# Attention inside a fused transformer layer: the order of scores, fill work and weighted sums on TensorE, one step or two steps at a time

## The diff under test

TensorE's loop takes two steps at a time. ScalarE's loop keeps its single steps, but the copy of a finished O unit now stands ahead of the copy of the denominators.

```diff
-            for it in range(NIT):
+            for it in range(0, NIT, 2):
                 if it < NST:
                     scores(it)
-                for (n, i, npart) in pl.at[it]:
+                    scores(it + 1)
+                for (n, i, npart) in pl.at[it] + pl.at[it + 1]:
                     unit_part(n, i, npart)
                 if it >= 2:
                     weighted(it - 2)
+                    weighted(it - 1)
@@ ScalarE, in each step, after the exponentials
+                for n in pl.end[it] if it < NIT else []:
+                    if U[n][0] == "O":
+                        ...
+                        e.copy(at_[o % 2][:, half * 512:(half + 1) * 512], PB[6 + n % 2][:, :]
+                               ).then_inc(s_f[n % 2], 1)
                 for g in range(NG):
                     ...
                     if f + kn + 1 == it:
                         e.wait_ge(s_pv, f + kn)
                         ...
                         e.activation(den[:, :], PB[5][:, :], fn).then_inc(s_dn, 1)
                         ...
-                for n in pl.end[it] if it < NIT else []:
-                    ... (the same lines, at their old place)
```

More of the change, by code:

```diff
@@ L868, in _ @@
                         r.then_inc(s_ex, 1)
+                for n in pl.end[it] if it < NIT else []:
+                    if U[n][0] == "O":
+                        o, half = U[n][1], U[n][2]
+                        e.wait_ge(s_fu, n + 1)
+                        if o >= 2 and half == 0:
+                            e.wait_ge(s_us[o % 2], 16 * (o // 2))
+                            e.wait_ge(s_z, o - 1)
+                        e.copy(at_[o % 2][:, half * 512:(half + 1) * 512], PB[6 + n % 2][:, :]
+                               ).then_inc(s_f[n % 2], 1)
                 for g in range(NG):
```

## What the kernel has to compute

```python
def layer(x):                       # x: (8, 2048, 1024) float32
    x = x + layernorm(attention(layernorm(x)))
    x = x + layernorm(ffn(layernorm(x)))
    return x

def attention(x):                   # 16 heads of 64, causal
    q, k, v = split(x @ Wq), split(x @ Wk), split(x @ Wv)
    s = q @ k.T / sqrt(64) + slope[h] * (arange(T) - (2048 - 1))
    return merge(softmax(mask(s)) @ v) @ Wo

def ffn(x):                         # 8 experts, the best 2 of each token
    z = layernorm(x) * g + b
    w = normalized_top2(softmax(z @ rW + rb))
    out = sum_e w[e] * (gelu(z @ W1[e] + b1[e]) @ W2[e] + b2[e])
    return x + out
```

## Baseline

| what | value |
|---|---|
| time, median of 3 runs | 1445.08 us |
| profiled execution: its own time | 1449.37 us |
| profiled execution: span of the slowest core | 1447.6 us |
| TensorE busy, share of the span | 1223.7 us, 85% |
| ScalarE busy | 603.0 us, 42% |
| VectorE busy | 582.2 us, 40% |
| attention's exponentials (L866) | x896, 316.0 us busy, 45.3 to 626.6 us |

### Its profile

How to read it: one execution, slowest core, us unless ns; L and a number is a source line. 1 busy time by engine, 2 the same in 40 slices (tenths; PEclk the granted TensorE clock), 3 DMA queues, 4 the chain that set the end, 5 groups by cost and what they waited for, 6 DMA issues and landing times.

```text
span 1447.6 us, 26383 instructions; the slowest of 8 cores (1426.8 to 1447.6 us)
## 1 busy us (share of the span) xinstructions
PE 1223.7 (85%) x8163; PEld 626.6 (43%) x8163; DVE 582.2 (40%) x1319; ACT 603.0 (42%) x1601; POOL 335.8 (23%) x345
## 2 busy tenths in 40 slices
PE   2949999898998989871599999999999999999900
PEld 1313323322232323331466666666666666666500
DVE  4355676666553564564321212121212121212138
ACT  1214656665668777871222332223222322332227
POOL 2000000111111111102533434343434253331200
PEclk9969999989999999995699999999999999999955
DMA  9763564665567999999626745839669962899998
GB/s 174 134 134 59 103 131 89 132 133 111 110 120 117 138 172 137 174 195 227 159 60 127 211 72 89 262 46 222 159 104 273 235 105 45 131 225 234 212 287 306
DMA packets 68033, 222.81 MB, mean 154 GB/s; under 512 B 16528, under 2 KB 19712, under 8 KB 62592
## 3 DMA queue, kind: packets, MB, share of 16 engines
q0 software_dynamic: 48960, 154.84, 59.0%
q1 hardware_dynamic: 18944, 66.30, 13.8%
HBM read 434.72 MB, written 85.97 MB: 360 GB/s over the span
## 4 chain that ended last, share of the span: by engine, by line
PE 69%; DMA 14%; DVE 7%; DVEq 4%; issue 4%; ACT 2%; SPq 0%; POOL 0%; ACTq 0%; POOLq 0%
PE pb L820 21%; PE pb L807 20%; PE pb L625 7%; PE pb L681 5%; PE pb L708 5%; DMA W2b<-w2b,idx 3%; PE pb L634 3%; PE pb L644 3%; DMA xr<-x 3%; PE pb L713 3%; DVEq L967 2%; DMA xt<-x 2%; DMA at<-x 2%; DMA accd<-at 1%; PE pb L790 1%
## 5 line engine op out<-in xcount | busy, mean ns | idle before, releaser
L866 ACT ACTIVATE slab<-pb 128x512 bf16<-128x512 f32 (+3 forms) x896 | 316.0, 475 | 192.9 <-PE pb L681 189.5
L948 ACT ACTIVATE hT<-pb,b1p 128x256 bf16<-128x256 f32 x352 | 165.9, 473 | 472.1 <-PE pb L807 468.9
L807 PE MATMUL pb<-zTa,W1a 128*128 128x256 bf16 x1536 | 172.8, 273 | 3.5 <-DVE zTa L1283 2.3
L820 PE MATMUL pb<-W2a,hT 128*128 128x512 bf16 x768 | 167.7, 379 | 0.0
L807 PE MATMUL pb<-zTb,W1b 128*128 128x256 bf16 x1408 | 157.1, 272 | 2.1 <-ACT hT L948 2.1
L807 PEld LDWEIGHTS pb<-zTa,W1a 128*128 128x128 bf16 x1536 | 139.6, 97 | 37.2 <-issue 6.0
L820 PE MATMUL pb<-W2b,hT 128*128 128x512 bf16 x704 | 153.7, 379 | 0.4 <-DMA W2b<-w2b,idx 0.4
L708 PE MATMUL pb<-slab,VS 128*64 128x512 bf16 (+3 forms) x640 | 125.9, 378 | 31.3 <-DVE slab L1129 29.3
L807 PEld LDWEIGHTS pb<-zTb,W1b 128*128 128x128 bf16 x1408 | 127.3, 97 | 32.4 <-issue 4.3
L490 POOL DMA_DIRECT2D w2b<-w x56 | 32.5, 581 | 432.5 <-PE pb L681 432.3
L713 PE MATMUL pb<-slab,FS 128*64 128x512 bf16 (+3 forms) x640 | 118.7, 359 | 0.0
(11 more groups left out here) (235 smaller groups left out, 1377.0 us busy)
## 6 DMA issues: line engine op xcount, KB each, us to landing
w2b<-w POOLq DMA_DIRECT2D x56, 512.0 KB
x1f<-x1d SPq DMA_DIRECT2D x4, 2048.0 KB, 34.9
accf<-accd SPq DMA_DIRECT2D x8, 1024.0 KB, 16.0
y<-accf SPq DMA_DIRECT2D x16, 512.0 KB, 7.1
xt<-x SPq DMA_DIRECT2D x14, 512.0 KB, 10.6
x1d<-xt SPq DMA_DIRECT2D x14, 512.0 KB, 10.6
xr<-x SPq DMA_DIRECT2D x13, 512.0 KB, 6.4
accd<-at SPq DMA_DIRECT2D x12, 512.0 KB, 8.1
```

The lines of the kernel that those rows point to most:

```text
L807: r = e.matmul(PB[4 + fc % 2][:, 0:256], W1s[h][:, w0:w0 + 128], zT[h][:, cc * 256:(cc + 1) * 256], start=(cc == 0), stop=(cc == 7))
L820: r = e.matmul(PB[2 * i + hs][:, :], hT[:, fc * 256 + i * 128:fc * 256 + i * 128 + 128], W2s[h][:, fc * 1024 + hs * 512:fc * 1024 + hs * 5 ...
L866: r = e.activation(slab[it % 4][:, hp * 512 + a0:hp * 512 + a1], PB[2 * (it % 2) + hp][:, a0:a1], AF.Exp, bias=float(bias), scale=0.125)
L948: e.activation(hT[:, fc * 256:(fc + 1) * 256], PB[4 + fc % 2][:, 0:256], AF.Gelu, bias=b1[:, 16 * p + fc:16 * p + fc + 1], scale=1.0).then ...
```

## Forecast, written ahead of the run

TensorE was taken to set the pace through most of attention, with ScalarE close behind. Savings of 25 us, less 4 us for ScalarE, plus 2 us in the last block, made 23 us off: 1422 us, range 1404 to 1441 us.

## Timing with the edit

The edit cost 0.7% of the run time.

The changed kernel takes 1455.98 us (median of 7 runs, 1451.71 to 1462.51) against 1446.09 us for the kernel before in the same set of runs. The ratio is 1.007, with a 95% interval of 1.0047 to 1.0094: slower by 0.7%. The prediction had been 1422 us. A few executions fall in a slower state of the chip, whatever the kernel (one run of the kernel before took 1571.01 us), and the ratios leave them out.

What follows compares the result with a forecast made beforehand.

Steps and rivals of the forecast that it cites:

- 4 us lost to ScalarE's pace: First three query blocks: ScalarE, at 1.21 us plus output copies against 1.27 us a step, takes about 4 us off the saving.
- The step that failed: Pairs of steps: exponentials must end before the next pair's second scores, but first scores keep ScalarE fed; little cost expected.
- The saving on array changes: Attention steps: three half-array/full-array changes per two steps instead of six, 0.10 us each; 25 us over 192 steps.
- The waits for masks: Attention: they shrink, since a weighted sum follows its scores at a greater distance; no size given.
- The last block: Last query block, 128 steps, half without fill and near ScalarE's pace: 8 us saved, most of it lost.
- The DMA: End of attention: a 20.98 us store and 23.92 us load, DMA share 0.9 to 1.0, lose most of 8 us.
- The other side: Attention: ScalarE stalls, lower clock and longer transfers together give 1455 us; chance of slower by over 0.2% was 0.10.
- a stall on ScalarE in each pair: Attention, part of the 1455 us case: TensorE stalls on ScalarE in each pair; no separate size or chance.
- a lower clock: Part of the 1455 us case: the granted clock falls below its 0.91 to 1.00; no separate time or chance.
- transfers that take 10 to 15 us longer: End of attention, part of the 1455 us case: crowded DMA stretches the store and load by another 10 to 15 us.

## Afterwards

### Why the prediction was wrong

The prediction said 1422 us, 84% for faster, from this sum: 25 us saved in the first three query blocks by fewer changes between half-array and full-array work, 4 us lost to ScalarE's pace, 8 us saved in the last block but mostly swallowed by the DMA. The kernel became slower, by a ratio of 1.007 (1.0047 to 1.0094), 1455.98 us.

**The main cause is a wait that the new order puts ahead of the longest piece of independent work.** Once in every group but the last, 31 times, a pair of steps (a step is the attention of one query block to 128 keys) holds the whole Q and K projections of the next group: 16 matmuls, 3.6 us, that need nothing from ScalarE. Before, they stood behind one step's scores, whose banks were already free, and the next step's scores came after them, when the exponentials they wait for had ended. With both steps' scores in front, the second ones wait for the exponentials of the last step of the pair before, since there are only two steps' worth of score banks, and TensorE stands still with Q and K behind it. In the traces Q starts 1.84 us after the first scores instead of 0.40 us in one such pair, the pair takes 6.37 us instead of 5.37, and the 31 pairs 240.7 us instead of 211.3. Summed over the 31 pairs (mean of the eight cores), the stretch from the first scores to Q grew from 19.0 to 53.9 us, and Q starts at least 0.9 us later in 21 of them. Some 10 us of this growth are the second scores' own time, which has only moved (an estimate, 31 x 0.33 us from the distance of a step's scores to what follows them). With only the second scores of those 31 pairs put behind Q and K, and everything else as changed, the kernel runs at 0.9904 (0.9875 to 0.9933) of the time before. With the new order in those 31 pairs alone, it runs at 1.0166 (1.0123 to 1.0209). Either way these pairs are worth 24 us, and with the second scores behind Q the stretch ahead of Q is back at 23.5 us. The Trainium skill, page "PSUM — Partial Sum Buffer", section "Engine vs sequencer instructions", says that matmuls start and complete in program order. The trace agrees: Q's first matmul starts at 530.89 us, behind the second scores that began at 529.74 us after their wait and that give it none of its inputs.

**Two smaller parts came with it.** The fill (parts of projections that stand between scores and weighted sums) that follows K in the same pair now waits for VectorE's copy of K, since the weighted sums and scores that used to stand in between have moved: in 12 of the 31 pairs, 10.1 us in all on the mean core, where the kernel before has none and the kernel with the second scores behind Q and K has 4.0 us. And the granted clock was at its lower level, half of full speed, for 27.3 us of the 31 pairs instead of 15.3 (14.1 with the second scores put back). Between the cores of the changed kernel, each microsecond at the lower level in attention goes with 0.48 us of later end; by that, an estimate, the clock has some 6 of the 29.4 us. No run separates these parts from the wait for the exponentials; the order of the scores brings and removes them together.

**The step that failed** is the sentence that the exponentials of a pair must end before the second scores of the next, "but the first scores keep ScalarE fed, so this should cost little". The condition was seen and its price taken from ScalarE's side, in pairs with ordinary fill: 1.21 us of exponentials in a step of 1.27 us. It was wrong for the pairs with Q and K. Its price there was put at nothing; the stretch ahead of Q took 34.9 us more. Just ahead of such a pair stand the short weighted sums of the diagonal, so TensorE arrives early: the pair ahead of one of them took TensorE 529.05 - 526.99 = 2.06 us, while it gave ScalarE two full steps' exponentials, and a copy of an output tile came between them. ScalarE's timeline there, in the kernel after (start us, us, then the instruction and, in brackets, idle time before it and what ended it):

```profile
527.53 1.09 ACT L869 ACTIVATE slab<-pb 128x512 bf16<-128x512 f32 x2 [0.80 <-PE pb L681]
528.50 0.59 ACT L879 COPY at<-pb 128x512 f32<-128x512 f32 x1
528.97 1.12 ACT L869 ACTIVATE slab<-pb 128x512 bf16<-128x512 f32 x2
529.93 0.65 ACT L888 ACTIVATE den<-pb 128x512 f32<-128x512 f32 x1
530.41 2.13 ACT L869 ACTIVATE slab<-pb 128x512 bf16<-128x512 f32 x4
535.96 0.60 ACT L869 ACTIVATE slab<-pb 128x512 bf16<-128x512 f32 x1 [3.42 <-PE pb L681]
```

TensorE started the first scores at 529.05 us. The exponentials that the second ones need run from 528.97 to 530.09 us, and Q starts at 530.89 us. Afterwards ScalarE is idle for 3.42 us, while TensorE makes up for Q and K (2.85 us at the same place in the kernel before). Each engine in turn waits for the other.

**The saving on array changes held.** It was put at 0.10 us for each change and 25 us less 4 us in the first three blocks. A pair with fill in both steps fell from 2.84 to 2.49 us, 0.12 us for each of the three changes, and the pairs of these blocks without Q and K took 211.0 us instead of 227.6: 16.6 us. The 25 us had counted all 192 steps at 0.13 us, but 48 of them are in the pairs with Q and K, which lost 20.2 us in these blocks; so the blocks together gained nothing. The waits for masks were to shrink as well; on the slowest cores they fell only from 29.3 to 28.0 us. The Trainium skill, page "TensorEngine Tiling (Array Packing)", section "Key Properties", says that changing the tiling mode drains TensorE. The cost of 0.12 us a change here fits that; the trace shows the cost and not the drain.

**The last block gave nothing, as forecast, but not for the reason given.** It was to save 8 us and lose most of them to the DMA. Its pairs without Q and K went from 136.4 to 135.3 us, so there was almost nothing to lose. Where one step in two has fill, the second scores wait for ScalarE and hold up fill and weighted sums, and ScalarE then runs dry. TensorE's timeline, then ScalarE's, in the kernel after:

```profile
517.13 0.60 PE L681 MATMUL pb<-qTa,kT 64*128 64x512 bf16 x4
...
519.19 0.39 PE L681 MATMUL pb<-qTa,kT 64*128 64x512 bf16 x2
519.88 0.86 PE L681 MATMUL pb<-qTa,kT 64*128 64x512 bf16 x2 [0.30 <-ACT slab L869]
...
522.21 0.39 PE L681 MATMUL pb<-qTa,kT 64*128 64x512 bf16 x2
```

```profile
517.67 1.09 ACT L869 ACTIVATE slab<-pb 128x512 bf16<-128x512 f32 x2 [0.55 <-PE pb L681]
```

One pair takes 2.06 us and the next 3.02 us, with 0.55 us of idle ScalarE at the start, 2.54 us on average; the kernel before needed about 2.29 us for two such steps, at a steady 1.41 and 0.88 us. Over the block the pairs on the diagonal fell from 43.2 to 40.6 us, and those off it rose from 93.2 to 94.8 us: a part of what the fewer changes saved on the diagonal was given back here. This part is read from the traces; no run isolates it.

**The DMA took nothing that can be seen.** The prediction held that savings of the last block would be lost to a store of 20.98 us and a load of 23.92 us at the end of attention. With the second scores of the 31 pairs put back behind Q and K, the last weighted sum started 14 us earlier than before (608 against 622 us, medians of the cores), the first expert matmul 19 us earlier (680 against 700 us), and the kernel was 14 us faster (0.0096 of 1451 us). Nothing was lost on the way. But these 14 us were gained in the first three blocks, and the last block saved nothing, neither there nor in the changed kernel; so whether the DMA would have swallowed a saving of the last block stays open. The store and the load stood in the chain of the slowest core of one execution; on the mean of the cores, the stretch from the last weighted sum to the last write of the router's input was 32.7 us before and 29.2 us after.

**The other side had been named, and its 1455 us came close in part by luck.** It was added up from a stall on ScalarE in each pair, a lower clock, and transfers that take 10 to 15 us longer. The stall is real, but its price lies in 31 pairs: the others became shorter as a whole. The clock has the small part told above (0.955 of full speed over attention before, 0.949 after). Of the longer transfers nothing is seen: the chain that ended last has no transfer at the end of attention any more.

ScalarE's moved copy has no effect that can be seen: with it alone the ratio was 0.9988 (0.9951 to 1.0024).

### What to carry to other kernels

When work of an in-order engine is grouped to save switches, look at each piece that moves forward, and at what it waits for at the exact place where it lands: a wait that was hidden behind long independent work costs its full length once it stands in front of that work. Check the irregular steps (group ends, diagonals, whole projections) by themselves, since the average pace of two engines says nothing of them. Look also at what the long work leaves behind: a buffer that it fills needs time to be copied out before the next piece can use it. Here the grouping pays, 0.99 of the time, once the long work stands between the two scores.

### What was not expected of the hardware

One change of array shape (half-array scores to full-array fill, fill to weighted sums, weighted sums to scores), with nothing to wait for, costs 0.11 to 0.12 us, and the trace shows it only as distance between starts, not as idle time.

A wait can be just as hard to see. The scores of the two heads, which run side by side on the two halves of the array, take 0.39 us together where nothing holds them. In the pair with Q and K shown above, each head's scores start 0.14 us after the end of the exponentials that free their bank, so they run one behind the other and take 0.86 us. The wait named is 0.30 us, while Q starts 1.44 us later than before, counted from the first scores. In the 31 pairs the named waits for exponentials rose from 1.3 to 12.4 us (mean of the eight cores), where the stretch ahead of Q grew by 34.9 us, some 10 us of it the scores' own time. The starts of the neighbours are the better measure.
